# Projecting routing's first chunk inside the attention's last unit, with padding writes and one weight load moved

**Profiler page.** One profiled execution on the slowest core, in us unless ns is written; L12 is line 12 of the kernel. 1 busy time (PEld: TensorE's weight loads), 2 busy tenths in 40 slices (PEclk: granted clock), 3 DMA queues, 4 the chain that ended last, 5 costly groups with the idle time before them and its releaser, 6 DMA issues. The chain is left out here.

```text
span 1676.1 us, 32630 instructions
## 1 busy us (share of the span) xinstructions
PE 1549.6 (92%) x10078; PEld 846.4 (50%) x10078; DVE 1334.6 (80%) x3006; ACT 1018.4 (61%) x1745; POOL 197.3 (12%) x372
## 2 busy tenths in 40 slices
PE   7588998979988999999999999999998868999997
PEld 6465665645553222332232233323222758999996
DVE  5899999846778889888888888888882666777773
ACT  2699999925446777777677776777776542222221
POOL 3011111122110000000000000000000261222222
PEclk9799999999999999999999999999999988999999
DMA  3300110126857322221222222223201767655661
GB/s 106 88 8 14 49 47 16 35 79 213 247 177 194 70 54 56 71 70 43 59 69 64 49 66 70 51 52 69 70 14 51 218 232 247 204 205 207 204 206 58
DMA packets 159142, 171.95 MB, mean 103 GB/s; under 512 B 72912, under 2 KB 118992, under 8 KB 159008
## 3 DMA queue, kind: packets, MB, share of 16 engines
q1 hardware_dynamic: 153600, 156.60, 32.1%
q0 software_dynamic: 4432, 13.50, 2.0%
q10 hardware_dynamic: 976, 0.24, 0.1%
HBM read 120.73 MB, written 49.23 MB: 101 GB/s over the span
## 5 line engine op out<-in xcount | busy, mean ns | idle before, releaser
L1624 ACT ACTIVATE at_p<-at_pst 128x512 f32<-128x512 f32 x1024 | 539.4, 601 | 218.2 <-PE at_pst L1722 207.2
L1637 DVE TENSOR_REDUCE at_mx<-at_pmx 128x1 f32<-128x512 f32 x980 | 621.8, 682 | 59.6 <-PE at_pmx L1703 58.7
L1703 PE MATMUL at_pmx<-at_k,at_q 96*128 96x512 bf16 x980 | 375.0, 383 | 0.0
L1722 PE MATMUL at_pst<-at_q,at_k 99*128 99x512 bf16 x1024 | 352.9, 381 | 14.0 <-ACT at_p L1624 10.6
L1732 PE MATMUL at_pacc<-at_p,at_v 128*32 128x512 f32 x2048 | 272.7, 604 | 0.9 <-ACT at_p L1624 0.7
L1703 PEld LDWEIGHTS at_pmx<-at_k,at_q 96*128 96x128 bf16 x980 | 95.0, 97 | 233.2 <-DVE at_mx L1637 176.0
L1722 PEld LDWEIGHTS at_pst<-at_q,at_k 99*128 99x128 bf16 x1024 | 99.2, 98 | 164.1 <-ACT at_p L1624 100.1
L873 PE MATMUL ws_pA<-ident,ws_A 128*128 128x128 f32 x1088 | 149.8, 283 | 24.7 <-ACT ws_A L655 21.8
L2234 ACT ACTIVATE ex_hT<-ex_pH 128x1024 f32<-128x1024 f32 x39 | 39.9, 1023 | 202.4 <-PE ex_pH L2289 202.4
L873 PEld LDWEIGHTS ws_pA<-ident,ws_A 128*128 128x128 f32 x1088 | 119.9, 144 | 84.6 <-ACT ws_A L655 39.5
L2249 DVE STREAM_TRANSPOSE ex_zr<-ex_row 32x64 f32<-32x64 f32 x608 | 143.2, 235 | 17.2 <-DMA ex_row<-scratch_routed 9.1
(11 more groups left out here) (271 smaller groups left out, 1565.5 us busy)
## 6 DMA issues: line engine op xcount, KB each, us to landing
ex_w<-in_L_ffn_w SPq DMA_DIRECT2D x39, 1024.0 KB, 5.4
at_q<-scratch_qs SPq DMA_DIRECT2D x192, 64.0 KB, 2.8
at_k<-scratch_ks SPq DMA_DIRECT2D x192, 64.0 KB, 2.9
ex_row<-scratch_routed SPq DMA_DIRECT2D x39, 258.0 KB, 5.0
scratch_v<-gp_v SPq DMA_DIRECT2D x8, 1024.0 KB, 7.9
at_v<-scratch_v SPq DMA_DIRECT2D x32, 256.0 KB, 3.4
w<-in_L_ffn_w SPq DMA_DIRECT2D x16, 512.0 KB, 4.3
scratch_qs<-gp_split SPq DMA_DIRECT2D x16, 384.0 KB, 3.1
```

The source lines that it names most:

```text
L1624: a.activation(pt[k // 2 % 4][:, k % 2, :], pst[bank(k)][:], ACT.Exp).then_inc(exped, 1)
L1637: v.reduce_max(mx[u % 2][:, m // 2, m % 2:m % 2 + 1], pmx[bank(m)][:], AX.X).then_inc(red, 1)
L1703: nc.tensor.matmul(pmx[bank(m)][:], qst[u][0:ROWS, h, nt * P:(nt + 1) * P], kst[u][0:ROWS, h, kh * HALF:(kh + 1) * HALF], start=True, stop ...
L1722: nc.tensor.matmul(pst[bank(k)][:], kst[u][:, h, t * P:(t + 1) * P], qst[u][:, h, p * HALF:(p + 1) * HALF], start=True, stop=True).then_in ...
```

**Starting point.**

| What | Before |
|---|---|
| median of three runs | 1676.86 us |
| profiled execution, its own time | 1678.0 us |
| its span in the trace | 1676.1 us |
| TensorE matmuls busy | 1549.6 us (92%) |
| VectorE busy | 1334.6 us (80%) |
| ScalarE busy | 1018.4 us (61%) |
| GpSimd busy | 197.3 us (12%) |
| TensorE's granted clock, 1297 to 1307 us of the span | 0.56 |
| the same, 1324 to 1352 us | 1.00 |
| the same, 1376.5 to 1387 us | 0.50 |

**Task.**

```python
def _ffn_ref(x, ...):
    x = x + _msa(_layernorm(x, ln1_w, ln1_b), w_qkv, w_proj)      # _msa ends in y @ w_proj
    x = x + _moe_mlp(_layernorm(x, ln2_w, ln2_b), gate_w, gate_b, w1, w2)
    return x

def _moe_mlp(x, gate_w, gate_b, w1, w2):
    logits = xf @ gate_w + gate_b
    one_hot = jax.nn.one_hot(jnp.argmax(logits, axis=-1), E)       # one expert for each token
    h = jax.nn.gelu(jnp.einsum('td,edh->teh', xf, w1), approximate=True)
    y = jnp.einsum('teh,ehd->ted', h, w2)
    return jnp.einsum('te,ted->td', one_hot, y)
```

**Patch.** Routing's first chunk is transposed, projected and added to its residual inside the attention's last unit and right behind it: four steps transpose a tile each, VectorE copies the transposed tiles, and the products of the four tiles are issued in the last two steps, before the last product with the values, and behind it. The second chunk of Y is loaded in the attention's stage too. Routing then begins with the transposes of chunk 1. The padding rows, which were written by eight transfers ahead of the third chunk's load, are written in pairs behind the loads of chunks 3 to 6. The first expert tile's weight is loaded from expert 0's address, ahead of the wait for the table of tiles; the table gains one operation, so that expert 0 always has a first tile. ScalarE's square root table is called for at routing's start. (A variable is renamed too, from first to lead.)

```diff
 attention, queue of loads
-            chunk = slice(0, first_in[0].shape[1] * P)
-            sp.dma_start(first_in[0][:], dr["Y"][chunk, :].rearrange("(t p) c -> p t c", p=P)).then_inc(first_loaded[0], 16)
-            sp.dma_start(first_in[1][:], dr["y0"][chunk, :].rearrange("(t p) c -> p t c", p=P)).then_inc(first_loaded[1][0], 16)
+            sp.dma_start(first.yc[:], tokens(dr["Y"], 0)).then_inc(first.y_in, 16)
+            sp.dma_start(first.y0[:], tokens(dr["y0"], 0)).then_inc(first.y0_in[0], 16)
+            sp.wait_ge(first.turned, 1)
+            sp.dma_start(first.yc[:], tokens(dr["Y"], 1)).then_inc(first.y_in, 16)
             store_y(UNITS - 1, UNITS // RING - 1, RING - 1)
...
 attention, VectorE
             units(dve, unit)
+            dve.wait_ge(later_in, 16 * len(later))
+            dve.wait_ge(first.turned, 1)
+            for k in range(KC):
+                ins = v.tensor_copy(yT[:, k, :], pY[k][:])
+            ins.then_inc(first.yTd, 1)
             invert(UNITS - 1)
             normalise(UNITS - 1, UNITS // RING - 1, RING - 1)
+            dve.wait_ge(first.outed, 1)
+            dve.wait_ge(first.y0_in[0], 16)
+            for n in range(2):
+                ins = v.tensor_tensor(first.x2[:, 2 * n:2 * n + 2, :], pO[n], first.y0[:, 2 * n:2 * n + 2, :], ALU.add)
+            ins.then_inc(first.added, 1)
...
 attention, TensorE
+            def turn_first(t):
+                if t == 0:
+                    pe.wait_ge(first.y_in, 16)
+                    pe.wait_ge(red, UNITS * MAXIMA)
+                for k in range(KC):
+                    last = nc.tensor.transpose(pY[k][:, t * P:(t + 1) * P], first.yc[:, t, k * P:(k + 1) * P], ident[:])
+                if t == first.T - 1:
+                    last.then_inc(first.turned, 1)
+
+            def project_first(t):
+                if t == 0:
+                    pe.wait_ge(later_in, 16 * len(later))
+                    pe.wait_ge(first.yTd, 1)
+                for k in range(KC):
+                    last = nc.tensor.matmul(pO[t // 2][:, t % 2, :], yT[:, k, t * P:(t + 1) * P], first.wp[:, k, :],
+                                            start=(k == 0), stop=(k == KC - 1))
+                if t == first.T - 1:
+                    last.then_inc(first.outed, 1)
...
+                    if final and TURNED <= s < TURNED + first.T:
+                        turn_first(s - TURNED)
+                    if final and s >= PROJECTED:
+                        project_first(s - PROJECTED)
+
+            TURNED, PROJECTED = 1, 6
...
             units(pe, unit)
+            project_first(BT - PROJECTED)
             values(UNITS - 1, RING - 1, BT - 1)
+            project_first(BT - PROJECTED + 1)
...
 routing, queue of loads
             for i in range(1, CHUNKS):
-                if i == 2:
-                    sp.wait_ge(consts, CONSTS)
-                    for e in range(E):
-                        sp.dma_start(dr["routed"][e * REGION:e * REGION + P, :], padrow[:]).then_inc(pads_sent, 16)
                 sp.wait_ge(turned, i)
...
-                sp.dma_start(yc[:, 0:SIZES[i], :], tokens(dr["Y"], i)).then_inc(y_in, 16)
+                if i >= 2:
+                    sp.dma_start(yc[:, 0:SIZES[i], :], tokens(dr["Y"], i)).then_inc(y_in, 16)
                 if i >= 2:
                     sp.wait_ge(summed, i - 1)
                 sp.dma_start(y0[i % 2][:, 0:SIZES[i], :], tokens(dr["y0"], i)).then_inc(y0_in[i % 2], 16)
+                if PADS <= i < PADS + E // 2:
+                    sp.wait_ge(consts, CONSTS)
+                    for e in range((i - PADS) * 2, (i - PADS) * 2 + 2):
+                        sp.dma_start(dr["routed"][e * REGION:e * REGION + P, :], padrow[:]).then_inc(pads_sent, 16)
+            sp.dma_start(w1[0][:], io["L0_ffn_w1"][0, :, :].rearrange("(k p) n -> p k n", p=P)).then_inc(w1_in[0], 16)
             sp.wait_ge(table, TABLE)
-            e = sp.value_load(expert[0:1, :], min_val=0, max_val=E - 1)
-            sp.dma_start(w1[0][:], io["L0_ffn_w1"][bass.ds(e, 1), :, :].rearrange("e (k p) n -> p (e k) n", p=P)).then_inc(w1_in[0], 16)
             row = sp.value_load(at[0:1, :], min_val=0, max_val=E * REGION - P)
...
 routing, ScalarE, VectorE and TensorE
-            turn_out(0)
+            a.activation(warm[:], ident[:, 0:1], ACT.Sqrt)
...
-                if i is not None:
+                if i:
                     add(i)
...
+            c.link(v.tensor_scalar(tiles[:], tiles[:], MAGIC + 1, None, ALU.max))
...
-            turn(0)
             for i, prev, pp in rounds():
-                if i is not None:
+                if i:
                     project(i)
```

More of the change, by code:

```diff
@@ L95, in build @@
         yn, y_out = [sb(top, f"at_yn{i}", [P, 8, 2, 2 * DK]) for i in range(2)], [sem(f"at_y_out{i}") for i in range(2)]
+        first_sums = First(sem, first_in, first_loaded, projs, opening.residuals[0])
         with ExitStack() as both:
@@ L101, in build @@
                 attention(nc, sem, lambda *a: sb(ctx, *a), lambda *a: ps(ctx, *a), io, dr, ident, w2, w_in, proj_loads, projs_in,
-                          first_in, first_loaded, yn, y_out, att)
+                          first_sums, yn, y_out, att)
         expert, at = sb(top, "expert", [MT, 1], I32), sb(top, "tile_row", [MT, 1], I32)
@@ L106, in build @@
         with ExitStack() as ctx:
-            project_and_route(nc, sem, lambda *a: sb(ctx, *a), lambda *a: ps(ctx, *a), io, dr, ident, projs, projs_in, expert, at, first_in, first_loaded,
+            project_and_route(nc, sem, lambda *a: sb(ctx, *a), lambda *a: ps(ctx, *a), io, dr, ident, projs, projs_in, expert, at, first_sums,
                               [(s, 32 * (B * H // 2 // 4)) for s in y_out], row, row_in, w1, w1_in, opening.residuals)
@@ L996, in __init__ @@
         self.out_stored = [sem(f"ws_ot_out{i}") for i in range(2)]
+class First:
+    def __init__(self, sem, first_in, first_loaded, weights, x2):
+        (self.yc, self.y0), (self.y_in, self.y0_in) = first_in, first_loaded
+        self.wp, self.x2 = weights[0], x2
+        self.turned, self.yTd, self.outed, self.added = (sem("pg_" + n) for n in ("turned", "yT", "projected", "added"))
+        self.T = self.yc.shape[1]
 class Scores:
@@ L1480, in _, with attention @@
                     n += 1
-def attention(nc, sem, sb, ps, io, dr, ident, w2, w_in, later, later_in, first_in, first_loaded, yn, y_out, att):
+def attention(nc, sem, sb, ps, io, dr, ident, w2, w_in, later, later_in, first, yn, y_out, att):
     UNITS = B * H // 2
@@ L1504, in attention @@
     pmx = [ps(f"at_pmx{i}", [P, HALF]) for i in range(BANKS)]
+    yT = sb("at_first_yT", [P, KC, HALF])
     pacc, pm = ps("at_pacc", [P, HALF]), ps("at_pm", [P, 8, 2, 2 * DK])
@@ L1508, in attention @@
     negT = pm[0:PIECES, 0:2, :, :].rearrange("p t h d -> p (t h d)")
+    pY, pO = pmx[0:KC], [pmx[(KC + n) % BANKS][:].rearrange("p (t c) -> p t c", c=C) for n in range(2)]
     with nc.Block() as block, nc.allow_non_contiguous_dma(reason="per-channel vectors"):
@@ L1601, in _, with tokens @@
                 sp.wait_ge(y_out[n], 32 * per_batch)
-            chunk = slice(0, first_in[0].shape[1] * P)
-            sp.dma_start(first_in[0][:], dr["Y"][chunk, :].rearrange("(t p) c -> p t c", p=P)).then_inc(first_loaded[0], 16)
-            sp.dma_start(first_in[1][:], dr["y0"][chunk, :].rearrange("(t p) c -> p t c", p=P)).then_inc(first_loaded[1][0], 16)
+            def tokens(d, i):
+                return d[i * first.T * P:(i + 1) * first.T * P, :].rearrange("(t p) c -> p t c", p=P)
+            sp.dma_start(first.yc[:], tokens(dr["Y"], 0)).then_inc(first.y_in, 16)
+            sp.dma_start(first.y0[:], tokens(dr["y0"], 0)).then_inc(first.y0_in[0], 16)
+            sp.wait_ge(first.turned, 1)
+            sp.dma_start(first.yc[:], tokens(dr["Y"], 1)).then_inc(first.y_in, 16)
             store_y(UNITS - 1, UNITS // RING - 1, RING - 1)
@@ L1734, in values @@
                 last.then_inc(pv, 1)
+            def turn_first(t):
[15 more added lines that the diff above has]
+                    last.then_inc(first.outed, 1)
             def unit(w, i, u):
-                first = isinstance(w, int) and w == 0
+                final = isinstance(w, int) and w == UNITS - 1
+                begun = isinstance(w, int) and w == 0
                 pe.wait_ge(rows_in, (w + 1) * 48)
@@ L1753, in unit @@
                                 values(w, u, s - 1)
-                            elif not first:
+                            elif not begun:
                                 values(w - 1, (u - 1) % RING, BT - 1)
-                            if s == 2 and not first:
+                            if s == 2 and not begun:
                                 if turns(w - 1):
@@ L1760, in unit @@
                             if s == TURN and turns(w):
-                                if not first:
+                                if not begun:
                                     pe.wait_ge(yd, w)
```

(21 more changed lines are left out.)

**Estimate beforehand.** TensorE's own work was taken to bound the kernel, with transfer waits early in routing and at its end. Terms -7.9 - 2.5 + 2.0 + 0.3 + 0.8 = -7.3 us gave 1669.5; predicted 1669.3 us, range 1665.0 to 1673.6.

**After the run.** New time over old: 0.9972, so close to no change.

The changed kernel takes 1674.83 us, the median of 20 runs. The kernel before, run beside it, took 1680.37 us in its median of 20, not the 1676.86 us of its first three, so the two are compared by the ratio: 0.9972, 95% interval 0.9963 to 0.9980. That is 4.7 us less (0.0028 x 1680.37), with 3.4 to 6.2 us as the interval.

The account below looks back on a forecast made before the run.

Parts of the forecast that it names:

- 7.9 us saved at the head: Routing's start: chunk 2's projection at about 1308.7 instead of 1316.62, its load no longer behind padding; 7.9 us less.
- 2.3 us paid in the attention's last unit and at its end: Attention's last unit: 2.0 us charged for added projection and transposes, 0.3 us for VectorE's additions at the stage's end.
- the clock would still be slow: Routing's head: chunk 1's projection takes the place of chunk 0's, at 1300.15, expected still at the slow clock.
- the extra work keeps the clock up: Boundary from attention to routing: should the added work keep the clock up, up to 3 us more go.
- a late load there costs an estimated 0.8 us in all: Routing: two of four padding pairs fall into slices with transfers 8 or 9 tenths busy; 0.8 us more.
- 2.5 us from the early weight: Routing's end: first row block lands without a 1 MB weight load beside it, instead of in 5.60 us; 2.5 us less.
- The way to slower that the forecast named: Middle rounds: each padding pair delays the next load some 3 us, 12 in four; about 1681 us; slower 0.04.

**Why the prediction was wrong.**

The direction was right and the size was not: the terms of the sum gave 7.3 us less, measured are 4.7 (3.4 to 6.2), and the time of 1674.83 us lies outside the range, which ended at 1673.6. Part of that distance is not the change's: the kernel before timed 3.5 us higher over its 20 runs than in the first three, and 0.9972 of the first three's 1676.86 would be 1672.2 us, inside the range. So the ratio is the better judge; by it the gain was overrated by 2.6 us, and even the upper end of the interval, 6.2 us, is below the forecast.

**The main cause of the measured gain** is routing's head, the start of the stage, where 8.9 us are saved. With chunk 0 projected in the attention and no padding ahead of chunk 2's load, the time from routing's first transposes to chunk 2's projection fell from 19.56 to 10.64 us. Neither part brought it alone. With the padding put back ahead of that load the kernel took 0.9995 of the time before, as the load could only be issued at 1305.52 us. With chunk 0 put back in routing, and the square root table not called for early, it took 1.0002: the head was 1.3 us shorter and the padding pairs cost 3.1 us in the middle. The table's load of 1.28 us stood on the chain there, so how much of this is chunk 0's place alone isn't shown.

**Head and attention's tail.** The forecast was 7.9 us saved at the head and 2.3 us paid in the attention's last unit and at its end, 5.6 net. Measured were 8.9 saved and 1.5 paid (28.56 against 27.08 us from the first load of Y to routing's start), 7.4 net. The forecast that the clock would still be slow held for the projection (6.40 us, 3.72 at full speed), but not quite: the first transposes and the first projection took 7.50 us together, against 8.48 before, and 7.3 to 7.6 us in all five other kernels with chunk 0 in the attention. That is the 1.0 us above the forecast; the forecast had held it possible that the extra work keeps the clock up, for up to 3 us more, and 1.0 came. No run shows apart whether it is the extra work that brought it. The payment was smaller than charged. ScalarE's steps with a transpose in them kept their length (2.4 us), and the additions on VectorE ran beside the last store of Y; the 1.5 us come from the products of the first three tiles, and only the fourth tile's fell into a wait.

**The step that failed: "a late load there costs an estimated 0.8 us in all", the price of the padding pairs.** In the profiles they cost more. In the changed kernel the load of Y issued at 1323.83 us, behind a pair at 1321.44, with the next pair at 1328.91 and beside GpSimd's scatters, took 8.32 us, where the same load took 5.4 to 6.8 us in the four kernels without pairs in routing and 8.3 to 9.0 us in the four with them; transfers from 1324.8 to 1332.2 us were at a busy share of 1.05 (the profile's share can come out above 1) and 333 GB/s. TensorE waited 1.89 us for it. Then it ran at half clock: transposes 1.97 instead of 0.93 us, the next ones 1.71 instead of 0.87, the projection 4.42 instead of 3.62, 2.7 us together. The stretch from chunk 2's projection to chunk 4's first scatter grew from 39.62 to 44.19 us, 4.6 us and not 0.8. The forecast looked for the cost where the transfers had been 8 or 9 tenths busy; the pair ahead of the late load went out where they had room (0.67 busy from 1317.0 to 1324.8 us), and only then did the stretch fill up. And it had no term for the clock behind a wait. All four profiles with pairs in routing show 42.7 to 44.4 us here, all four without 39.6 to 40.1. With all padding written in the attention's last unit, where the transfers are nearly idle (31 GB/s in the changed kernel), the kernel took 0.9963 of the time before. That is 1.5 us below the changed kernel where its single profile shows 4.1, within overlapping intervals. With the weight load issued later in both, the same comparison gave 2.4 us. How much of the 4.6 us the median execution pays stays open.

**The second step that failed: 2.5 us from the early weight.** The row block did land sooner, 2.73 instead of 5.60 us. But the weight's 1 MB has to pass somewhere, and at 1356 us it fills the transfers (0.99 busy, against 0.64 with the weight behind the table). Chunk 4's scatters land late, chunk 8's rows need their buffer, and ScalarE stands 2.70 us. The way from chunk 4's first scatter to the start of the last one grew by 1.9 us. What is left of the step is 0.8 us in the traces, and nothing that the times show: with the weight load alone put back behind the table the kernel took 0.9970 of the time before (0.9955 to 0.9986), against 0.9972. Issued 15.6 us later it didn't help either (0.9978): the last scatters then took 4.23 us to land instead of 2.96. By the times this step missed most (2.5 us forecast, none measured), by the traces the pairs' (0.8 forecast, 4.6 measured); the intervals don't decide between them.

By the traces the sum is -8.9 + 1.5 + 4.6 - 0.8 = -3.6 us (3.7 unrounded), near the measured -4.7. The profiled execution itself is only 1.0 us shorter than that of before, as it lost another 2 us to the slow clock in the experts' first two tiles and began its last attention unit 0.85 us later. The way to slower that the forecast named (each pair holding back a load) was thus the right one, at one load (in one of the profiles two) instead of four.

The Trainium skill, "DMA: Bandwidth & Descriptors", section "Issuing engines are not separate DMA queues", says that transfers started by the scalar, sync or gpsimd engine end up on the same 16 DMA engines and interleave. The trace agrees: a load issued by SyncE took 8.32 us with padding writes and GpSimd's scatters under way, and 6.1 us in the kernel before with scatters and no padding write; and SyncE's weight load held GpSimd's scatters back.

**What to carry to other kernels.**

Bytes moved off the critical path are still bytes. Before a write or a load is moved, add up what the transfers carry in the stretch it moves to (here 333 to 350 GB/s at a busy share of about 1) and look for who waits there on a buffer. A stretch where they are nearly idle, like the attention's last unit at 31 GB/s, is the place for them. A wait on TensorE may cost more in slow clock behind it than in itself, so a price for it is a range and not its length. And where two parts of a change free the same step, each alone can time as nothing (0.9995 and 1.0002 here).

**What the runs showed of the hardware.**

TensorE's wait of 1.89 us in the changed kernel was followed by half speed. The windows of the changed kernel around its wait (us from and to, length, busy us and count of PE, PEld, DVE, ACT and POOL, granted clock, transfers' busy share, GB/s; the share can come out above 1):

```profile
1328.40:1330.30 1.90, 1.90 (x18) 1.79 (x16) 1.28 (x2) 1.03 (x3) 1.59 (x2) 1.00 1.01 356
1330.30:1332.20 1.90, 0.01 (x2) 0.00 (x1) 1.61 (x8) 0.00 (x0) 1.29 (x3) 0.69 1.06 365
1332.20:1336.20 4.00, 4.00 (x31) 3.94 (x31) 1.32 (x8) 1.30 (x2) 1.28 (x5) 0.50 1.09 383
```

TensorE was fully busy up to 1330.30 us at granted clock 1.00 (2.4 GHz). In the 1.9 us without work the granted clock fell, 0.69 on average, and the following 4 us of full work were done at 0.50 (1.2 GHz). So the short wait cost more behind it (2.7 us) than in itself.

The length of a wait doesn't tell by itself whether the clock falls. In the kernel before TensorE waited 2.05 us for a load, and the transposes behind it ran at full speed (1.09 us), at granted clock 1.00:

```profile
1314.43 1.09 PE L2091 MATMUL pg_pY<-ident,first_y 128*128 128x128 f32 x8 [2.05 <-DMA first_y<-scratch_Y]
```

A wait of 0.38 us (the kernel with its padding in the attention) left the clock at 1.00. One of 0.42 us (the kernel with the weight issued after chunk 7's placing) was followed within 0.7 us by the half clock: TensorE was fully busy ahead of it and behind it, and the granted clock was 0.56 from 1352.5 to 1354.0 us and 0.50 from there to 1356.0. Behind a wait of 2.49 us (the weight behind the table) the transposes still ran at full speed and the slow clock came after them. What decides it these runs don't show.

The Trainium skill, "TensorE: Matmul & The Clock Gate", section "What's actually happening", calls the throttled clock the default state that activity releases; that the lower level is half of the full one, this trace shows.
